# Second half's projections among the first unit's score tiles, and GpSimd's products at the attentions' ends

### What is the reference?

```python
x = x + 0.5 * _L0_ffn_ref(_layernorm(x), ...)
x = x + _L0_attn_ref(_layernorm(x), keys, values, ...)     # 16 heads of 8, relu(q), relu(k), relu(v), adds its input
x = x + 0.5 * _L0_ffn_ref(_layernorm(x), ...)
x = x + 0.5 * _L1_ffn_ref(_layernorm(x), ...)
x = x + _L1_attn_ref(_layernorm(x), ...)
x = x + 0.5 * _L1_ffn_ref(_layernorm(x), ...)

def _L1_attn_ref(x, W_qkv, q_scale, k_scale, W_out):
    q, k, v = jnp.split(jnp.einsum('bsd,de->bse', x, W_qkv), 3, axis=-1)
    q = _layernorm(q, q_scale)
    k = _layernorm(k, k_scale)
    ...
    scores = jnp.einsum('bshd,bthd->bhst', q / jnp.sqrt(Hd), k)      # 16 heads of 8
    scores = jnp.where(future, jnp.finfo(scores.dtype).min, scores)
    attn = jax.nn.softmax(scores, axis=-1)
    return jnp.einsum('bsd,de->bse', jnp.einsum('bhst,bthd->bshd', attn, v).reshape(B, S, D), W_out)
```

### Which lines change?

In the causal attention, the second half's projections and their copies on ScalarE move out of the preparation into the plan, one step "W" behind each of the first eight score tiles of unit 0. Two groups of unused matmuls there go away, with three waits. At the ends of chunks, VectorE keeps the reciprocals; the products (and for the first attention's last chunk the sums into x) go to GpSimd. In the second routed feed-forward 34 unused matmuls become 22 ahead and 14 behind the first hidden tile, and in the first expert layer 4 between the halves become 14.

```diff
--- before.py
+++ after.py
@@ -104,6 +104,8 @@
             if causal and u in (4, 5) and n % 3 == 1 and n < 24:
                 ring.append(("R", u - 2, n // 3))
             ring.append(("M", u, item))
+            if causal and u == 0 and n < J:
+                ring.append(("W", J + n))
         if causal and u in (3, 4):
             ring.append(("Q", u - 1))
         if not causal and u in (0, 2, 4):
@@ -561,6 +563,12 @@
                     pool.wait_ge(sm("rden0"), FP * (c + 1))
                     link(pool.tensor_tensor(NUM[:, cols], NUM[:, cols], DEN[:, cols], ALU.mult))
                     pool.tensor_tensor(Xf[:, cols], Xf[:, cols], NUM[:, cols], ALU.add).then_inc(sm("x_attn0"), 1)
+                elif step[0] == "F" and step[1:3] == (B - 1, S // CH - 1):
+                    piece = FP * (NCH - 1) + step[3]
+                    cols = slice(piece * P, (piece + 1) * P)
+                    pool.wait_ge(sm("rden0"), piece + 1)
+                    link(pool.tensor_tensor(NUM[:, cols], NUM[:, cols], DEN[:, cols], ALU.mult))
+                    pool.tensor_tensor(Xf[:, cols], Xf[:, cols], NUM[:, cols], ALU.add).then_inc(sm("x_last0"), 1)
 
 
 
@@ -581,7 +589,7 @@
 
             for i in range(8):
                 split_piece(1, i)
-            n = 0
+            finished = 0
             for step in PLAN[1]:
                 if step[0] == "M" and fourth_item(1, step):
                     max_parts(1, step[1] - 1)
@@ -589,6 +597,12 @@
                     max_parts(1, last_unit)
                 elif step[0] == "R":
                     split_piece(step[1], step[2])
+                elif step[0] == "F":
+                    piece0 = (2 * step[1] + step[2]) * CH + step[3] * P
+                    cols = slice(piece0, piece0 + P)
+                    finished += 1
+                    pool.wait_ge(sm("rden1"), finished)
+                    pool.tensor_tensor(NUM[:, cols], NUM[:, cols], DEN[:, cols], ALU.mult).then_inc(sm("ctx"), 1)
 
 
         @block.tensor
@@ -641,13 +655,14 @@
                                   XT[:, q * CH:(q + 1) * CH], start=True, stop=True).then_inc(sm(f"hidp{k}"), 1)
 
                 if k != 0:
-                    keep_clock(34)
+                    keep_clock(22)
                 transpose_x(k, 0)
                 if k == 0:
                     pe.wait_ge(sm("f0_in"), 16 * 7)
                 gates(k, Wg0, 0)
                 if k != 0:
                     first(0)
+                    keep_clock(14, 0)
                 transpose_x(k, 1)
                 gates(k, Wg0, 1)
                 if k == 0:
@@ -753,7 +768,7 @@
                 if k == 3:
                     pe.wait_ge(sm("f1_in"), 16 * 4)
                 gates(k, Wg1, 0)
-                keep_clock(4, 6)
+                keep_clock(14 if k == 3 else 4, 6)
                 transpose_x(k, 1)
                 gates(k, Wg1, 1)
                 for n in range(NT):
@@ -825,6 +840,15 @@
                             mm = pe.transpose(dst[:, t * P:(t + 1) * P], RAW[:, 4 * c + t, w, :], ident[:, :])
                         mm.then_inc(sm(f"mxp{a}"), 1)
                         m += 1
+
+                def project_tile(n):
+
+                    if n == 2:
+                        pe.wait_ge(sm("comb3"), NT - 1)
+                    if n >= 4:
+                        pe.wait_ge(sm("v1"), 2 * (n - 3))
+                    pe.matmul(qkv_bank(n)[:, 0:3 * D], XT[:, n * P:(n + 1) * P], Wqkv,
+                              start=True, stop=True).then_inc(sm("qkvp"), 1)
 
                 for half in range(2):
                     if a == 1:
@@ -844,14 +868,9 @@
                     if half == 0:
                         pe.wait_ge(sm("a1_in"), 16 * 3)
                         pe.wait_ge(sm("wqkv_in"), 16)
-                    for n in range(half * J, (half + 1) * J):
-                        if n == 2:
-                            pe.wait_ge(sm("comb3"), NT - 1)
-                        if n >= 4:
-                            pe.wait_ge(sm("v1"), 2 * (n - 3))
-                        pe.matmul(qkv_bank(n)[:, 0:3 * D], XT[:, n * P:(n + 1) * P], Wqkv,
-                                  start=True, stop=True).then_inc(sm("qkvp"), 1)
                     if half == 0:
+                        for n in range(J):
+                            project_tile(n)
                         pe.wait_ge(sm("v1"), 2 * J)
                         transpose_qk(0)
                         keep_clock(10, 6)
@@ -859,11 +878,7 @@
                             pe.wait_ge(sm("parts1"), split + 1)
                             keep_clock(12, 6)
                 if a == 1:
-                    keep_clock(4, 2)
                     transpose_qk(1)
-                    for landed in ("scr1_0", "scr1_1", "qstack1_0"):
-                        pe.wait_ge(sm(landed), 16 * 3)
-                        keep_clock(4, 0)
                 if a == 0:
                     keep_clock(6, 6)
                     pe.wait_ge(sm("parts0"), 1)
@@ -932,6 +947,8 @@
                         m += 1
                     elif step[0] == "Q" and a == 1:
                         transpose_qk(step[1])
+                    elif step[0] == "W":
+                        project_tile(step[1])
                     elif step[0] == "E":
 
                         _, u, k2, i = step
@@ -1045,6 +1062,15 @@
 
             def attention(a, k):
                 units = attention_units(a == 1)
+
+                def copy_tile(n):
+
+                    act.wait_ge(sm("qkvp"), n + 1)
+                    act.activation(RAW[:, n], qkv_bank(n)[:, 0:2 * D].rearrange("p (w d) -> p w d", w=2), ACT.Copy)\
+                        .then_inc(sm("v1"), 1)
+                    act.activation(values_of(n), qkv_bank(n)[:, 2 * D:3 * D].rearrange("p (h d) -> p h d", h=NH),
+                                   ACT.Copy).then_inc(sm("v1"), 1)
+
                 for half in range(2):
                     copy_xt(k, True, half)
                     if a == 0:
@@ -1053,12 +1079,9 @@
                             act.activation(XT[:, c * CH:(c + 1) * CH], bank(4 + c % 2), ACT.Relu, bias=bqc[:, 0:1])\
                                 .then_inc(sm("qf0"), 1)
                         continue
-                    for n in range(half * J, (half + 1) * J):
-                        act.wait_ge(sm("qkvp"), n + 1)
-                        act.activation(RAW[:, n], qkv_bank(n)[:, 0:2 * D].rearrange("p (w d) -> p w d", w=2), ACT.Copy)\
-                            .then_inc(sm("v1"), 1)
-                        act.activation(values_of(n), qkv_bank(n)[:, 2 * D:3 * D].rearrange("p (h d) -> p h d", h=NH),
-                                       ACT.Copy).then_inc(sm("v1"), 1)
+                    if half == 0:
+                        for n in range(J):
+                            copy_tile(n)
                 n = 0
                 sums = 0
                 for step in PLAN[a]:
@@ -1070,6 +1093,8 @@
                         act.activation(PR[:, n % NSLOT, off:CH], score_bank(n)[:, 0:CH - off], ACT.Exp)\
                             .then_inc(sm(f"p{a}"), 1)
                         n += 1
+                    elif step[0] == "W":
+                        copy_tile(step[1])
                     elif step[0] == "T":
                         u = step[1]
                         at = shift_item(a, u)
@@ -1459,19 +1484,12 @@
                                 normalise_tiles(2, 0, J)
                             for par in range(2):
                                 dve.wait_ge(sm(f"ogout{a}_{par}"), 64 * 2 * landed)
-                        if a == 0 and c < NCH - 1:
-
-                            dve.reciprocal(DEN[:, cols], DEN[:, cols]).then_inc(sm("rden0"), 1)
-                            continue
-                        link(dve.reciprocal(DEN[:, cols], DEN[:, cols]))
-                        if a == 1:
-                            dve.tensor_tensor(NUM[:, cols], NUM[:, cols], DEN[:, cols], ALU.mult).then_inc(sm("ctx"), 1)
-                            continue
-                        link(dve.tensor_tensor(NUM[:, cols], NUM[:, cols], DEN[:, cols], ALU.mult))
-                        tile = X[:, c * CH // P + i, :]
-                        link(dve.tensor_tensor(tile, tile, NUM[:, cols], ALU.add))
-                        if i == FP - 1:
-                            moments(NCH - 1)
+                        dve.reciprocal(DEN[:, cols], DEN[:, cols]).then_inc(sm(f"rden{a}"), 1)
+                        if a == 0 and c == NCH - 1 and i == FP - 1:
+                            for piece in range(FP):
+                                dve.wait_ge(sm("x_last0"), piece + 1)
+                                n = c * CH // P + piece
+                                mark(dve.bn_stats(st6[:, n, :], X[:, n, :]))
                             normalise_tiles(2, J, NT)
                 settle()
                 if a == 1:
```

### What does the profiler show before the change?

One profiled execution on the slowest core, in us unless ns is written; L12 is line 12 of the kernel. 1 busy time (PEld: TensorE's weight loads), 2 busy tenths in 40 slices (PEclk: granted clock), 3 DMA queues, 4 the chain that ended last, 5 costly groups with the idle time before them and its releaser, 6 DMA issues.

```text
span 802.4 us, 12452 instructions
## 1 busy us (share of the span) xinstructions
PE 730.3 (91%) x4227; PEld 304.7 (38%) x4227; DVE 621.5 (77%) x1638; ACT 409.1 (51%) x819; POOL 82.7 (10%) x230
## 2 busy tenths in 40 slices
PE   5887999999999898989958999999999999987995
PEld 4433222232232234454334444333434344434542
DVE  7764978998989546679986789988779875506798
ACT  4622277788788823211032056457777777771200
POOL 1004022021201100000000404400000000000000
PEclk9896599999999987969988879999999999999898
DMA  4122112310000000000005240543100000000001
GB/s 136 29 57 67 51 48 74 88 35 15 12 12 15 15 7 1 0 13 0 1 0 147 70 104 14 122 120 79 28 8 8 8 9 8 9 20 9 1 0 53
DMA packets 17345, 29.95 MB, mean 37 GB/s; under 512 B 5097, under 2 KB 13561, under 8 KB 16121
## 3 DMA queue, kind: packets, MB, share of 16 engines
q1 hardware_dynamic: 17186, 29.03, 14.3%
q10 hardware_dynamic: 96, 0.13, 0.1%
HBM read 18.25 MB, written 6.16 MB: 30 GB/s over the span
## 4 chain that ended last, share of the span: by engine, by line
PE 62%; DVE 26%; issue 4%; ACT 3%; DMA 3%; SPq 1%; ACTq 0%; DVEq 0%; POOL 0%
PE PS L968 16%; PE PS L951 15%; PE PS L915 14%; DVE X L1316 7%; DVE MX L1422 4%; ACT PR L1070 2%; PE PS L599 2%; PE PS L852 2%; DVE st L1149 1%; PE PS L954 1%; PE PS L765 1%; DVE XN L1159 1%; PE PS L918 1%; DMA XD<-OG 1%; PE PS L612 1%
## 5 line engine op out<-in xcount | busy, mean ns | idle before, releaser
L1422 DVE TENSOR_REDUCE MX<-PS 128x1 f32<-128x512 f32 (+3 forms) x560 | 341.4, 668 | 74.0 <-PE PS L915 36.9
L1070 ACT ACTIVATE PR<-PS 128x512 f32<-128x512 f32 (+3 forms) x640 | 302.8, 539 | 116.7 <-PE PS L954 69.9
L915 PE MATMUL PS<-KSB,QSA 72*128 72x512 bf16 (+3 forms) x640 | 220.2, 368 | 7.3 <-DVE MX L1422 4.5
L951 PE MATMUL PS<-QSA,KSB 75*128 75x512 bf16 (+3 forms) x640 | 217.8, 358 | 6.0 <-ACT PR L1070 5.1
L968 PE MATMUL PS<-PR,V 128*16 128x512 f32 (+3 forms) x1280 | 152.0, 543 | 2.1 <-ACT PR L1070 1.7
L951 PEld LDWEIGHTS PS<-QSA,KSB 75*128 75x128 bf16 x640 | 61.8, 99 | 176.0 <-ACT PR L1070 126.4
L915 PEld LDWEIGHTS PS<-KSB,QSA 72*128 72x128 bf16 x640 | 64.0, 101 | 66.8 <-DVE MX L1422 30.3
L999 ACT ACTIVATE XD<-PS 128x512 f32<-128x512 f32 x24 | 17.6, 764 | 112.9 <-PE PS L612 112.7
L1316 DVE SCALAR_TENSOR_TENSOR X<-PS,SEL,X 128x128 f32<-128x128 f32 x256 | 71.3, 344 | 3.2 <-PE PS L765 1.4
L765 PE MATMUL PS<-We,XD 128*128 128x512 f32 x128 | 66.3, 652 | 3.9 <-DVE X L1316 3.8
L599 PE MATMUL PS<-onesb,identb 128*128 128x512 bf16 x224 | 56.1, 400 | 5.1 <-DVE XD L1468 3.8
(11 more groups left out here) (184 smaller groups left out, 615.7 us busy)
## 6 DMA issues: line engine op xcount, KB each, us to landing
QSA<-scr_q SPq DMA_DIRECT2D x18, 384.0 KB
KSB<-scr_k SPq DMA_DIRECT2D x12, 384.0 KB
XD<-OG SPq DMA_DIRECT2D x124, 32.0 KB
scr_q<-XD SPq DMA_DIRECT2D x24, 128.0 KB, 2.4
QSA<-scr_q SPq DMA_DIRECT2D x12, 192.0 KB
KSB<-scr_k SPq DMA_DIRECT2D x6, 192.0 KB
scr_k<-XN SPq DMA_DIRECT2D x9, 128.0 KB, 2.4
X<-in_L_attn_queries SPq DMA_DIRECT2D x2, 512.0 KB, 4.1
```

The lines of the kernel that those rows point to most:

```text
L915: mm = pe.matmul(dst[:, o:o + w], QS[0:SHIFT_ROW, 2 * b + c, 4 * g + i, s0:s0 + P], KSof(b, t0)[0:SHIFT_ROW, 4 * g + i, tl:tl + w], start= ...
L951: mm = pe.matmul(score_bank(n)[:, 0:CH - off], KSof(b, tt * P)[0:ROWS, 4 * g + i, tl:tl + P], QS[0:ROWS, 2 * b + c, 4 * g + i, off:CH], st ...
L1070: act.activation(PR[:, n % NSLOT, off:CH], score_bank(n)[:, 0:CH - off], ACT.Exp)\
L1422: dve.tensor_reduce(MX[:, u % 2, t0 // CH, st, i0:i0 + nh], bank(m % 4)[:, 0:nh * w].rearrange("p (i t) -> p i t", i=nh), AX, ALU.max)\
```

### How long did it take before?

| quantity | value |
| --- | --- |
| three runs | 811.38, 802.39, 806.38 us; median 806.38 |
| profiled execution | 804.16 us, span 802.4 us |
| TensorE matmul busy | 730.3 us (91%), 4227 instructions |
| VectorE busy | 621.5 us (77%) |
| ScalarE busy | 409.1 us (51%) |
| GpSimd busy | 82.7 us (10%) |
| mean granted clock of TensorE | 0.92 |
| chain that ended last | PE 62%, DVE 26%, issue 4%, ACT 3%, DMA 3% |
| the line of `keep_clock` (L599) | 224 matmuls, 56.1 us busy |

### Did it help?

Run time went down by 0.77%.

The changed kernel takes 798.82 us (median of 7 runs, 796.84 to 800.53); the kernel before, on the same chip, 805.14 us (7 runs, 802.39 to 811.38). The ratio is 0.9923, with an interval of 0.9901 to 0.9945: about 6 us less. Ratios here leave disturbed runs out (one of 1663.69 us with the projections put back, one of 807.64 us of the changed kernel run again), so they need not be the quotients of the medians. The forecast was 797.5 us, 792 to 803.

A forecast was written before the change was run, and what follows sets the result against it. Around the second attention's start TensorE's order of work was taken to set the time, with VectorE's chain at the first attention's end. 4 + 2.2 + 2.5 + 0.9 = 9.6 us, against 0.7 us for hops, gave 797.5 us, range 792 to 803.

The forecast's parts named there:

- First attention's end: At the first attention's end, product and sum go behind the next reciprocal on GpSimd; statistics end about 2.2 us earlier.
- Second attention's start: Unit 0's scores go before the second half's projections; unit 0 ends near 449 instead of 453, 4 us gained.
- the first maximum's time: At the second attention's start, VectorE's first maximum of a score tile in unit 0 was put at about 438.
- The unused matmuls: Second routed feed-forward and first expert layer: clock held up for transposes and gates, 1 us and 1.5 us gained.
- Chunks' ends in the causal attention: Products moved to GpSimd at the causal attention's chunk ends: last end gains 0.4 us, earlier quarters 0.5, together 0.9.
- the last end: The causal attention's last chunk end, where the products moved to GpSimd were to gain 0.4 us.
- The strongest way to the other side: Second attention's start: clock stays at 0.50 through 450 and beyond, exponentials start later, 808 us; slower by over 1%: chance 0.04.
- new hops between engines: A cost of 0.7 us set against the summed gains, for the change's new hops between engines.

### Why was the prediction right, and where it was wrong?

**The main cause of the gain is that GpSimd took the products behind VectorE's reciprocals, and the moved projections come second.** With only the products and sums moved to GpSimd the kernel took 800.88 us against 804.75 (ratio 0.9953, 0.9929 to 0.9976); with only the projections moved, 802.82 us (0.9966, 0.9942 to 0.9989); with all of the change but the projections, 800.04 us against 805.95 (0.9922), with all but the products 801.39 (0.9941), and with all of it 800.51 (0.9895). The intervals overlap, so the times alone don't give the order of the two. The traces do: the products bring 2.2 us at the first attention's end and about 2 us at the end of the causal attention's first chunk (28.4 to 28.7 us against 30.2 to 30.5; 1.0 us, 31.7 against 32.7, where the clock fell there), which covers the 3.8 us measured for them alone; the projections bring 2.5 us, and in four of their five traces a fall of the clock takes about as much back. The forecast of 797.5 us met 798.8 us, and its order was another: it gave 4 us to the projections, 2.5 to the moved unused matmuls and 2.2 to the first attention's end. That it came so close is in part luck: it had 1.5 us too much for the projections and 1.4 too much for the unused matmuls, and it knew neither the 2 us at the first chunk's end nor the fall of the clock there.

**First attention's end: right in mechanism and size.** The forecast was 2.2 us from putting product and sum behind the next reciprocal. From the last copy of the heads to the statistics' end it took 12.05 us before and 9.87 after; in all five traces with GpSimd's products it was 9.86 to 9.88, in all three without 12.03 to 12.05. GpSimd's operation was sized at 0.35 us and took 0.46; it hardly mattered, since a piece's two operations (0.94 us with the gaps) take little more than a reciprocal of 0.85.

**Second attention's start: right mechanism, the gain mis-sized at 4 us; it was 2.5.** The step that failed is the first maximum's time. It was put at 438, 8.8 us sooner; measured from the expert layer's last sum it came 7.0 us sooner. In front of the first score tile TensorE stood for 1.82 us behind the transposes. At 1.2 GHz the transposes took 1.94 us, where they took 1.04 in the kernel before with the clock up. No releaser is named for that wait; twelve loads of 192 KB for the stacked heads were moving from 423.6 until about 440, so a load is the likeliest, and this was only argued, not tried. The other half held: the projections between the score tiles were to take back 4.8 of the 8.8 us, and the first to ninth maximum takes 4.8 us longer (9.02 against 4.26). The move also took away sixteen unused matmuls (3.8 us of TensorE in the kernel before) between the projections and the first score tile; how much of the gain is theirs was not tried apart. Over the five traces with the moved projections, the stretch from the expert layer's last sum to the ninth maximum is 40.6 us on average (40.00 to 41.03), over the three without 43.1 (42.64 to 43.37).

**The unused matmuls: 2.5 us forecast, about 1 found.** That they would hold the clock up for transposes and gates was right in both places: VectorE's first read of the gates came 1.5 us earlier in the routed feed-forward and 1.1 in the expert layer. In the routed one, what failed is the step that an earlier gate is an earlier end. The clock fell some 20 us later instead, from 321.3 to 324.7, where second-layer matmuls run, and 1.65 us went back: from the statistics' end to the layer's first sum into x it is 33.1 us before and 33.2 after. With the unused matmuls put back as they were, the kernel took 798.86 us, no more than with them moved (800.51 beside it).

**Chunks' ends in the causal attention: 0.9 us forecast, 0.4 of it for the last end and 0.5 for the three before it; both terms were mis-sized, and a fall of the clock was not in it.** At the first chunk's end VectorE's product behind each of four reciprocals delays the maxima that TensorE waits for; without it a group of maxima follows the last one 0.39 us sooner (3.19 against 3.58 us), and the stretch from the 90th to the 129th maximum is 28.4 to 28.7 us, where with it it is 30.2 to 30.5. At the second and third the products bring nothing: from the 129th maximum to the last chunk's first reciprocal it is 186.2 us before and 186.1 with only the products moved. At the last end they bring nothing that lasts. The last product comes 0.9 us sooner, but the output projection behind it waits for nine unused matmuls that the kernel before has there too. With the products on VectorE VectorE's first sum of the projection into x comes 7.17 to 7.18 us behind the first reciprocal (three traces); with them on GpSimd it comes 6.56 and 6.62 us behind it in two traces, and 7.50 to 7.60 in three, in which the granted clock was 0.50 for 6.8 us there and the nine unused matmuls took 4.02 us instead of 3.1. A kernel with fewer of them was not tried.

Against the gain at the first chunk's end, the granted clock fell to 0.50 for 10.2 us in this stretch in four of the five traces with the moved projections (the changed kernel is two of them), and in none of the three without, of which the kernel before has 3.4 us at 0.50 there. The stretch is then 31.7 us with GpSimd's products (three of three) and 32.7 without. So 2.4 us (32.7 against 30.2, both with moved projections and the products on VectorE) to 3.2 us (31.7 against 28.5, with and without moved projections) go back, about what the moved projections win at the start. The fall begins 0.65 to 0.86 us before the 90th maximum each time. Whether it comes from the order of the work, or from a shift of the work by some tenths of a microsecond against the clock's changes, is open. That the fall begins at the same place of the work in four traces speaks for the order; that one kernel with moved projections and the products on VectorE had it, and another did not, speaks for the shift, though these two differ in the unused matmuls as well. The Trainium skill ("TensorE: Matmul & The Clock Gate", section "What's actually happening") says that what gates the clock watches independently of the kernel's start, so that the same kernel changes clock at different places in different runs. The traces agree for the start, where the code is the same: the clock is 0.50 from 42.8 to 46.2 in the kernel before and 1.00 in the kernel after. They don't prove it for the first chunk's end.

**The strongest way to the other side** (the low clock staying through 450 and beyond, 808 us) did not come, though it was near: the clock was 0.50 from 427.1 to 437.4 and the first projection took 1.59 us, but from 437.4 until 451.0 it was up, and pairs of a score tile and a projection took 0.92 to 1.0 us. It was 0.50 again from 451.0 to 464.7, behind the last of the projections, as in the kernel before from 455.8 to 472.8.

**The sum.** By the stretches, in the first pair of traces: 2.2 (first attention's end), 1.1 (expert layer's gates), 2.2 (second attention's start, this pair), less 1.2 (first chunk's end: gain of the products less the fall of the clock), less 0.35 and 1.1 (last chunk and last layer): with the small ones 2.9 us of the 4.8, the other 1.9 lying before any changed instruction. The last layer's 1.1 is 0.55 gained at the output projection less 1.6 lost behind it, with the clock at 0.50 from 741 to 751; all seven traces taken after the first have the longer stretch there (20.2 us against 18.6), with only the products moved as with only the projections moved, so no single part of the change owns it. The timed difference of 6.2 us (4.4 to 8.0 by its interval) is larger than what one pair of traces accounts for; medians of one kernel differ by 1.7 us between two sittings (798.82 and 800.51), so the 3 us that are left are not assigned here. The 0.7 us that the forecast set against the gain for new hops between engines were not measured by themselves.

### What carries over to other kernels?

When a chain on one engine repeats "slow operation, quick operation" piece by piece, giving the quick one to an idle engine hides it whole, even if that engine takes over half again as long for it; look at every place that runs the same code, as a gain of the same size may be in the middle of the kernel, where the chain delays the busy engine's supply. Then look at what the next engine does before it reads the result: unused matmuls that were free behind the slower chain can become what the result waits for. Work moved into the gaps of a chain stops being free once the chain's pace is that engine's: count what it costs between two links, not only how much sooner the chain starts. And judge unused matmuls that are to hold the clock up by the end of the whole stage, since the low clock can turn up later in it.

### What did the runs show of the hardware?

- GpSimd's product of 128 x 128 float32 took 0.45 to 0.46 us and of 128 x 512 1.27 us; VectorE's took 0.29 us for 128 x 128. The difference is 2.1 ns for each further element of a row, and 0.19 us remain. The Trainium skill ("GPSIMD Engine Reference", section 3.1) states about 2.6 cycles for an element of such an operation, and a cost of dispatch on top; at the 1.2 GHz that it uses for this engine that is 2.2 ns, an estimate which the two durations bear out. Another two-input operation of 128 x 512 on GpSimd, in the splitting of queries and keys, took 1.16 us, somewhat less than that.
- VectorE's reciprocal of 128 x 128 takes 0.95 us by itself, and four without a wait between them take 3.39 us, 0.85 each.
- Unused matmuls are at their dearest just when the clock is low: fourteen took 4.24 us from 295.31 and 4.87 us from 341.69, stretches that ran in part at 1.2 GHz, while seventeen at the full clock took 3.83 us (from 334.86). At the last end nine took 3.1 us where the clock was 0.50 for 3.4 us and 4.02 us where it was 0.50 for 6.8 us.
- A fall of the clock costs less than half its length even where TensorE is busy throughout: 10.2 us at 0.50 went with a stretch at the first chunk's end that was 2.4 us (32.7 against 30.2) to 3.2 us (31.7 against 28.5) longer, and 3.4 us at 0.50 in the kernel before (530.9 to 534.3) with 0.3 us (30.51 against 30.23).
